# Seven block products for the adapter rows of two mixed-expert layers, and one choice of experts for both token halves

## What was changed

The adapter rows of both layers become one 2 by 2 block problem: rows of the first and of the second layer, by lower and upper half of the features, for both token halves. They are computed by seven block products in a chain of their own (banks HX, HY, HZ, HW), with four sums of the adapter rows (`sum_hs`) and the input sums T1 to T4 that the base output already uses. `choose` runs once for each layer over all eight samples. Both route products run first, in two banks; the order on TensorE, ScalarE and VectorE and the PSUM banks are laid out anew.

```diff
+            def split_hs():                      # ScalarE
+                act.wait_ge(hs_sum, 4)
+                high(HSR[:, 0:2, 0:D], HSF[:, 2:4, 0:D]).then_inc(hs_hi, 1)
+            def seed_h():
+                act.wait_ge(h1_done, 1)
+                high(HY[:, :], HX[:, :]).then_inc(h_seeded, 1)
+            def take_h2():
+                act.wait_ge(h2_done, 1)
+                high(usnap2[:, :], HX[:, :]).then_inc(h2_taken, 1)
...
-            split_a2()
+            split_hs()
+            copy_route(0)
+            copy_z(4)
+            copy_route(1)
             split_ms(S3, S1, 2)
+            seed_h()
             split_ms(S2, S4, 4)
+            take_h2()
+            exp_gap(0)
+            split_a2()
...
+            def sum_hs():                        # VectorE
+                for i, (one, two) in enumerate(((blocks(A2F, 0), blocks(A2F, 2)), (blocks(A2F, 0), blocks(A1F, 0)),
+                                                (blocks(A1F, 0), hs(HSF, 0, 1)), (blocks(A1F, 2), hs(HSF, 2, 1)))):
+                    nc.vector.tensor_tensor(hs(HSF, i, 1), one, two, ALU.subtract).then_inc(hs_sum, 1)
+            def add_h4():
+                nc.vector.tensor_tensor(HW[:, :], HZ[:, :], usnap2[:, :], ALU.add).then_inc(h4_done, 1)
+            def add_h22():
+                nc.vector.tensor_tensor(HZ[:, :], HZ[:, :], usnap3[:, :], ALU.add).then_inc(h22_done, 1)
...
-                for j in range(HS):
+                for j in range(B):
                     last = nc.vector.max(top8[:, j, :], logit[:, j, :])
...
-            choose(1)
-            add_v4(0)
-            gated(0)
-            add_v22(0)
-            gated(1)
-            choose(2)
-            choose(3)
+            add_h4()
+            split_a2()
+            gated(0)
+            split_n1()
+            split_gh(0)
+            add_h22()
+            add_v4(0)
+            gated(1)
+            split_gh(1)
+            add_v22(0)
+            choose(1)
...
             route(0)
-            hidden_1(0)
+            route(1)
             pe.wait_ge(z_copied, ZT)
             logits_1(0)
-            route(1)
-            hidden_1(1)
+            h_product(HX, 0, h_first, *of_x(0, 0), True).then_inc(h1_done, 1)
             logits_1(1)
-            hidden_2(0)
-            hidden_2(1)
+            h_product(HX, 0, h_sum(2), *of_u(T2), False).then_inc(h2_done, 1)
+            h_product(HY, 2, h_first, *of_x(2, 0), False).then_inc(hid_done, 1)
+            h_product(HZ, 0, h_sum(0), *of_u(T1), True).then_inc(h5_done, 1)
+            h_product(HX, 0, h_sum(1), *of_u(T3), False).then_inc(h3_done, 1)
+            h_product(HW, 0, h_sum(3), *of_x(2, 1), False).then_inc(hid_done, 1)
+            h_product(HX, 2, h_second, *of_u(T4), False)
```

More of the change, by code:

```diff
@@ L96, in build @@
         warm = at("warm", 4.59375, [P, 1])
[L97 to L111, removed]
         RB = at("RB", 6.28125, [P, E])
@@ L176, in build @@
         UTL = at("UTL", 202.5, [P, 4, 2, TOK], F32R)
+        A1F = at("A1F", 182.5, [P, KD, P])
+        HSF = at("HSF", 122.5, [P, KD, SN])
+        HSR = at("HSR", 122.5, [P, KD, SN], F32R)
         A2H = at("A2H", 84.5, [P, KD, P], F32R)
@@ L188, in build @@
         GS = ring("GS", 148.5, 2, [P, HS * NB, BLK], F32R, 2)
+        part_l = at("part_l", 152.5, [P, B, E])
+        part_m = at("part_m", 152.75, [P, B, E])
+        logit = at("logit", 153, [P, B, E])
+        top8 = at("top8", 153.25, [P, B, E])
+        top8_i = at("top8_i", 153.5, [P, B, E], U32)
+        top2_f = at("top2_f", 153.75, [P, B, 2])
+        gap = at("gap", 153.8125, [P, B, 1])
+        gap_e = at("gap_e", 153.84375, [P, B, 1])
+        half_sum = at("half_sum", 153.875, [P, B, 1])
+        gate2 = at("gate2", 153.90625, [P, B, 2])
+        onehot = at("onehot", 154, [P, B, 2, E])
+        chosen = at("chosen", 154.5, [P, B, 2, E])
+        gates = at("gates", 155, [P, B, E])
+        gates_t = at("gates_t", 155.25, [P, HALVES * BLK])
+        GTV = at("GTV", 155.5, [P, 2, HALVES * BLK], F32R)
         hid = ring("hid", 176.5, 2, [P, TOK], F32, 2)
@@ L192, in build @@
         GHL = ring("GHL", 192.5, 4, [P, TOK], F32R, 2)
-        route_t = at("route_t", 200.5, [RC, TOK])
+        route_t = at("route_t", 196.5, [RC, HALVES * TOK])
         pair_mask = cst[:, C_PAIR:C_PAIR + HS]
@@ L203, in build @@
         TGU = (PB[3], PB[2])
-        ROUTE, GATET, LOGITS = PB[6], PB[5], PB[4]
-        HID = (PB[7], PB[7], PB[6], PB[7])
+        ROUTE, GATET, LOGITS = (PB[6], PB[7]), PB[5], PB[4]
+        HX, HY, HZ, HW = PB[0:4]
+        HID = (HY, HW, HX, HZ)
         ZB = ((4, 5), (6, 7), (4, 5), (6, 7), (4, 5))
-        CHAIN = ((0, 1, 2, 3), (4, 6, 7, 1))
-        LAST = ((0, 0, 1), (0, 2, 0), (0, 1, 6), (1, 0, 3), (1, 2, 2), (0, 3, 4), (1, 1, 1), (1, 3, 7))
-        END = ((7, slice(0, QT)), (6, slice(QT, TOK)))
+        CHAIN = ((7, 1, 6, 3), (4, 0, 2, 1))
+        LAST = ((0, 0, 1), (0, 2, 7), (0, 1, 0), (1, 0, 3), (1, 2, 6), (0, 3, 4), (1, 1, 1), (1, 3, 2))
+        END = ((2, slice(0, QT)), (0, slice(QT, TOK)))
         def sems(*names):
@@ L223, in build @@
         rt2_hi, rt2_lo, a2_hi, a2_lo, ut_sum, ut_hi, ut_lo = sems("rt2_hi", "rt2_lo", "a2_hi", "a2_lo", "ut_sum", "ut_hi", "ut_lo")
+        hs_sum, hs_hi, hs_lo, h1_done, h_seeded, h5_done, h2_done, h2_taken, h4_done, h3_done, h3_taken, h22_done = sems(
+            "hs_sum", "hs_hi", "hs_lo", "h1_done", "h_seeded", "h5_done", "h2_done", "h2_taken", "h4_done", "h3_done", "h3_taken", "h22_done")
         v1_done, v_seeded, v2_done, v2_taken, v4_done, v3_done, v3_taken, v22_done = sems(
@@ L259, in vw, with hs @@
             return tile[:, k * VN:k * VN + ZN] if k < KD else tile[:, KD * VN:VW]
+        def hs(tile, j, low):
+            return tile[:, 2 * low + j // 2, (j % 2) * QT:(j % 2 + 1) * QT]
         def b_first(c):
@@ L635, in split_sw @@
                 act.wait_ge(sw_in, 16)
+                if q == 3:
+                    high(A1F[:, :, :], s_raw[:, KD * SN:SW].rearrange("p (k m) -> p k m", m=P))
                 high(SWH[:, q * n:(q + 1) * n], s_raw[:, q * n:(q + 1) * n]).then_inc(sw_hi, 1)
@@ L708, in split_a2, with take_h3 @@
             def split_a2():
-                high(A2H[:, :, :], A2F[:, :, :]).then_inc(a2_hi, 1)
+                high(A2H[:, 2:KD, :], A2F[:, 2:KD, :]).then_inc(a2_hi, 1)
+            def split_hs():
[7 more added lines that the diff above has]
+                high(usnap2[:, :], HX[:, :]).then_inc(h2_taken, 1)
+            def take_h3():
+                act.wait_ge(h3_done, 1)
+                high(usnap3[:, :], HX[:, :]).then_inc(h3_taken, 1)
             def split_n1():
@@ L716, in seed_v @@
                 act.wait_ge(v1_done, q + 1)
-                if q:
-                    act.wait_ge(hid_copied, 3)
+                act.wait_ge(hid_copied, 3 if q else 1)
                 high(PB[CHAIN[q][1]][:, :], PB[CHAIN[q][0]][:, :]).then_inc(v_seeded, 1)
@@ L724, in take_v2 @@
                     act.wait_ge(v4_done, q)
+                else:
+                    act.wait_ge(h4_done, 1)
                 high(usnap2[:, :], PB[CHAIN[q][0]][:, :]).then_inc(v2_taken, 1)
@@ L730, in take_v3 @@
                     act.wait_ge(v22_done, q)
+                else:
+                    act.wait_ge(h22_done, 1)
                 high(usnap3[:, :], PB[CHAIN[q][0]][:, :]).then_inc(v3_taken, 1)
@@ L734, in copy_route @@
                 act.wait_ge(route_done, h + 1)
-                if h:
-                    act.wait_ge(logits_done, h)
-                nc.scalar.activation(route_t[:, :], ROUTE[0:RC, :], ACT.Copy).then_inc(route_copied, 1)
+                nc.scalar.activation(route_t[:, half(h)], ROUTE[h][0:RC, :], ACT.Copy).then_inc(route_copied, 1)
             def copy_hid(n):
@@ L764, in _ @@
             split_ms(A12, A22, 0)
+            split_hs()
+            copy_route(0)
+            copy_z(4)
+            copy_route(1)
+            split_ms(S3, S1, 2)
+            seed_h()
+            split_ms(S2, S4, 4)
+            take_h2()
+            exp_gap(0)
             split_a2()
[L766 to L769, removed]
             copy_hid(0)
-            exp_gap(0)
-            copy_route(1)
+            seed_v(0)
             split_n1()
+            take_v2(0)
+            take_h3()
+            split_gh(0)
             copy_hid(1)
[L775 to L778, removed]
+            split_gh(1)
             take_v3(0)
             copy_hid(2)
-            split_gh(1)
-            exp_gap(2)
             copy_hid(3)
-            exp_gap(3)
+            exp_gap(1)
             seed_v(1)
@@ L787, in _ @@
             take_v2(1)
+            split_gh(3)
             take_v3(1)
-            split_gh(3)
         @block.vector
@@ L1132, in split_a2, with blocks, split_hs @@
                 dve.wait_ge(a2_hi, 1)
-                rest(A2L[:, :, :], A2F[:, :, :], A2H[:, :, :]).then_inc(a2_lo, 1)
+                dve.wait_ge(hs_sum, 2)
```

(179 more changed lines are left out.)

## What the kernel has to compute

```python
def _L1_cond_ref(x, language_ids, W, Wr, A, B):
    base = jnp.einsum('btd,od->bto', x, W)
    logits = jnp.einsum('btd,ed->bte', x, Wr) + bias[:, None, :]      # 5.0 on the sample's language
    topw, topi = jax.lax.top_k(logits, TOP_K)
    weights = jax.nn.softmax(topw, axis=-1)
    gates = jnp.sum(jax.nn.one_hot(topi, E) * weights[..., None], axis=-2)
    h = jnp.einsum('btd,erd->bter', x, A)
    return base + SCALING * jnp.einsum('bter,bte,eor->bto', h, gates, B)

def _L1_ffn_ref(x, W_base, b_base, W_router, A, B):
    base = xf @ W_base.T + b_base
    rw, sel = jax.lax.top_k(xf @ W_router.T, TOP_K)
    w = ...                                                           # softmax of the two, on their experts
    h = jnp.einsum('td,erd->ter', xf, A)
    return base + jnp.einsum('ter,te,eor->to', h, w, B) * SCALING

x = x + _L0_ffn_ref(_L0_cond_ref(x, ...), ...)
x = x + _L1_ffn_ref(_L1_cond_ref(x, ...), ...)
```

## Where the time went without the edit

| | before |
|---|---|
| median of runs | 299.5 us |
| profiled execution, its own time | 299.74 us |
| its span | 298.0 us |
| TensorE matmul busy | 293.1 us (98%), 1382 instructions |
| TensorE weight load busy | 242.1 us (81%) |
| VectorE busy | 208.1 us (70%), 410 instructions |
| ScalarE busy | 154.8 us (52%), 282 instructions |
| TensorE's share of the chain that ended last | 86% |

### Its profile

One profiled execution on the slowest core, in us unless ns is written; L12 is line 12 of the kernel. 1 busy time (PEld: TensorE's weight loads), 2 busy tenths in 40 slices (PEclk: granted clock), 3 DMA queues, 4 the chain that ended last, 5 costly groups with the idle time before them and its releaser, 6 DMA issues.

```text
span 298.0 us, 4238 instructions
## 1 busy us (share of the span) xinstructions
PE 293.1 (98%) x1382; PEld 242.1 (81%) x1382; DVE 208.1 (70%) x410; ACT 154.8 (52%) x282; POOL 8.6 (3%) x21
## 2 busy tenths in 40 slices
PE   8999999999999999999999999999999999999996
PEld 6698887888888888888888878878889986788785
DVE  2489899736666665868446778776876959828765
ACT  5379958515464656454455664657424856122210
POOL 1400000000000000000000000000000000000000
PEclk9999999999999999999999999999999999999999
DMA  6836523411322314040112665510000000000015
GB/s 197 243 101 178 173 60 116 146 53 36 107 84 58 112 31 125 18 124 2 52 37 70 233 260 163 228 35 2 0 0 0 3 0 0 2 0 0 1 61 223
DMA packets 13655, 24.84 MB, mean 83 GB/s; under 512 B 3010, under 2 KB 6738, under 8 KB 13250
## 3 DMA queue, kind: packets, MB, share of 16 engines
q1 hardware_dynamic: 12802, 22.24, 22.7%
q0 software_dynamic: 832, 2.33, 3.2%
HBM read 21.29 MB, written 2.10 MB: 78 GB/s over the span
## 4 chain that ended last, share of the span: by engine, by line
PE 86%; DVE 5%; ACT 3%; DMA 2%; issue 2%; SPq 1%; ACTq 0%; DVEq 0%
PE bank L1254 24%; PE bank L1255 23%; PE bank L1256 23%; PE bank L1498 3%; PE bank L1499 3%; PE bank L1274 3%; DMA w_sum<-in_w_gu 2%; PE bank L1327 2%; PE bank L1326 2%; DVE act L877 1%; PE bank L1510 1%; PE bank L1269 1%; PE bank L1349 1%; PE bank L1268 1%; PE bank L1511 1%
## 5 line engine op out<-in xcount | busy, mean ns | idle before, releaser
L1254 PE MATMUL bank<-PH,WSH 128*128 128x512 f32 x88 | 34.7, 395 | 0.7 <-DVE WSL L802 0.4
L1255 PE MATMUL bank<-PL,WSH 128*128 128x512 f32 x88 | 34.5, 392 | 0.0
L1256 PE MATMUL bank<-PH,WSL 128*128 128x512 f32 x88 | 34.3, 390 | 0.0
L1254 PE MATMUL bank<-TXH,WSH 128*128 128x512 f32 x64 | 25.0, 391 | 0.0
L1255 PE MATMUL bank<-TXL,WSH 128*128 128x512 f32 x64 | 25.0, 390 | 0.0
L1256 PE MATMUL bank<-TXH,WSL 128*128 128x512 f32 x64 | 24.9, 389 | 0.0
L1254 PEld LDWEIGHTS bank<-PH,WSH 128*128 128x128 f32 x88 | 16.6, 188 | 4.5 <-issue 1.0
L1256 PEld LDWEIGHTS bank<-PH,WSL 128*128 128x128 f32 x88 | 16.5, 188 | 3.6
L405 ACT ACTIVATE A0H<-act 128x512 fp32r<-128x512 f32 x11 | 6.9, 629 | 23.5 <-DVE act L886 22.0
L468 ACT ACTIVATE sil<-bank 128x512 f32<-128x512 f32 x22 | 12.8, 593 | 11.9 <-PE bank L1274 11.9
L1255 PEld LDWEIGHTS bank<-PL,WSH 128*128 128x128 f32 x88 | 16.6, 189 | 2.7
(11 more groups left out here) (239 smaller groups left out, 758.0 us busy)
## 6 DMA issues: line engine op xcount, KB each, us to landing
wd_raw<-in_w_dn SPq DMA_DIRECT2D x20, 256.0 KB, 2.8
w_raw<-in_w_gu SPq DMA_DIRECT2D x9, 512.0 KB, 3.5
v_raw<-in_l_v SPq DMA_DIRECT2D x1, 1792.0 KB, 8.1
out_t<-XF SPq DMA_DIRECT2D x7, 256.0 KB, 2.2
s_raw<-in_l_s SPq DMA_DIRECT2D x1, 1536.0 KB, 6.2
b_raw<-in_b_gu SPq DMA_DIRECT2D x88, 16.0 KB, 1.6
BGU<-BGU POOLq DMA_DIRECT2D x9, 128.0 KB, 2.2
XF<-in_x SPq DMA_DIRECT2D x4, 256.0 KB, 4.7
```

The costliest lines, as they stand in the source:

```text
L1254: nc.tensor.matmul(bank, wh, mh, start=start, stop=False, skip_group_check=True)
L1255: nc.tensor.matmul(bank, wh, ml, start=False, stop=False, skip_group_check=True)
L1256: return nc.tensor.matmul(bank, wl, mh, start=False, stop=stop, skip_group_check=True)
```

## Expected

The prediction took TensorE's issue of matmuls as the bound: 299.5 us, minus 1.4 for six matmuls, minus 0.3 for the second chain's wait, plus 0.2 for the first logits' wait, gives 298.0 us, range 297.4 to 299.1.

## Timing with the edit

The kernel now needs 0.67% less time.

The changed kernel takes 297.53 us (median of six runs, 297.44 to 297.91), against 299.58 us for the kernel before in the same comparison. The ratio is 0.9933, with a 95% interval of 0.9923 to 0.9943: 2.05 us less, 0.7%. The profiled execution took 297.91 us, with a span of 296.1 us.

A forecast was written before the change was run, and what follows sets the result against it.

The forecast's parts named there:

- What sets the time: Where the change acts, TensorE's issue of matmuls sets the pace, busy in the whole of 250 to 255 us.
- The six matmuls: In the adapter rows of both layers, 42 matmuls replace 48; six fewer at 0.227 us take 1.36 us off the path.
- The waits: Before the second base-output chain, TensorE loses 0.26 us waiting for VectorE to read the logits; most goes, counted as 0.3 us.
- The new wait for the first logits: After the first route copy, the first logits wait for another ScalarE copy, an estimated 0.2 us added.
- The choice of experts: On VectorE, both halves take about 6.0 us to the first half's gates, from 252.7 to 258.7 us.
- The second layer's choice: On VectorE, the second choice has 1.3 us to spare.
- The way to slower: First and third spreads wait 2.7 and 1.4 us if choice scales with width, giving 302.2 us; chance of slower 0.06.

## Afterwards

### Why the prediction was right, and where a term of it was off

**What sets the time.** It was said that TensorE's issue of matmuls sets the pace where the change acts, so that matmuls taken away come off the time in full. That held. From the first matmul of the first layer's router (the first route product) to the last matmul of the kernel it took 50.51 us before and 48.51 us after, 2.00 of the 2.05 us by which the whole kernel went from 299.58 to 297.53 us. The prediction was 298.0 us, so 0.5 us too much; the measured time lies 0.1 us inside the lower end of its range, 297.4 to 299.1 us.

**The six matmuls, the main cause.** Seven block products instead of eight make 42 matmuls of 48, and the prediction priced the six at their start distance, 0.227 us each, 1.36 us. This is the main cause of the gain: the changed kernel with plain products put back, its order kept, took 299.07 us, 1.54 us more than with the seven products, and in the trace the stretch from the first route product to the last matmul was 1.36 us longer. About two thirds of the 2.05 us is this.

**The price is the start distance, not the duration.** Each of these matmuls lasts 0.39 us in the trace, and six would be 2.3 us; their starts lie 0.227 us apart. The Trainium skill, in "TensorE: Matmul & The Clock Gate", section "Step-by-step: what each phase is for", says that the drain of one matmul overlaps the fill of the next, so that a stream costs its columns alone, and gives about 216 ns for 512 columns. The trace agrees with the overlap; its distance is 227 ns, 11 ns more than the page's figure.

**The waits, the term that was too small.** The base output comes from two chains of block products, and TensorE waited at the start of the second one, for VectorE to read the logits. The prediction took back 0.3 us for that wait and charged 0.2 us for a new wait of the first logits on a copy by ScalarE, a balance of 0.1 us gained. Measured it was 0.64 us. Three steps of that sum were off:

- At the start of the second chain TensorE lost 0.26 us, and the next matmul came another 0.10 us late. Both went, 0.36 us instead of 0.3.
- A second wait was missed, for ScalarE's copy of the running sum later in that chain: 0.16 us, with 0.11 us behind it. After the change 0.06 us of the two is left, so 0.21 us went.
- The new wait for the first logits, charged at 0.2 us, did not come. TensorE's last route product and the transposes for the logits behind it start 0.32 us apart after the change (248.00 to 248.32 us); before, the product ahead of those transposes did as well (248.71 to 249.03 us).

The first two make 0.57 us of the 0.64. The rest is small differences in start distance, of which no single one is over 0.1 us. In the kernel before, two of the matmuls that spread the gates over the adapter rows were moved in front of these two waits, and that alone took it from 299.59 to 299.08 us, by 0.43 us in the trace. With the whole new order and the single choice but plain products it took 299.07 us, by 0.64 us in the trace. So order alone gives 0.43 us; how the rest divides between order and single choice was not separated.

**The choice of experts.** The prediction put VectorE's choice for both halves at once at 6.0 us up to the first half's gates, since most of its short operations hardly grow. It started 0.5 us later than said, at 253.16 us, and had the first gates out at about 259.2 us, so 6.0 us, and was through at 259.92. TensorE's first spread of gates started at 260.28 us. The second layer's choice started at 270.83 us and had its first gates out at about 277.1 us, for a spread at 278.26 us: 1.1 us to spare, where 1.3 us was said. A product of gates on 64 elements took 0.22 us, on 128 elements 0.29. The Trainium skill, in "VectorE: DVE Perf Modes", section "The TRN2 errata — SBUF-src ops pay a fixed extra latency per instruction", gives (N + 151) / 0.96 ns for an fp32 tensor_tensor add, which is an estimate of 0.224 and 0.291 us here. The trace agrees.

**The way to slower.** It was said that if the choice grew with its width, TensorE would wait at the first and third spread, up to 302.2 us. It did not grow so: 6.8 us for both halves, where one took 4.9. But the sensitivity was real: with four choices of half the width in the same order the kernel took 302.88 us, and 301.52 us in the one run of four whose clock did not fall, slower than before the change either way. TensorE then waited at the second spread, for a gating that stood behind the second choice, and at the second chain. The merge was not priced in the prediction as a thing that the order needs; the run shows that this order does.

**Not additive.** Leaving six adapter matmuls out of the kernel before, without its new order, gave 298.51 us, 1.08 us less and not 1.36. TensorE then lost 0.62 us waiting for gated rows, which the matmuls had covered, and the 0.36 us that it used to lose at the second chain was gone. The six matmuls were worth the full 1.36 us in the new order, and not in the one of before.

### What to carry to other kernels

In a stretch where TensorE never waits, price a matmul by the distance between starts, and look for all starts that lie further apart than that, also those that come only 0.1 to 0.3 us late and that no list of waits names: the list for this part of the kernel is empty before and after, and they were a third of the gain. Before matmuls are taken out, ask which latency of another engine they cover; after that, the order has to be laid out anew. Short dependent VectorE operations on a few elements were merged with profit here, two halves in 6.8 us instead of 9.7, and that can be what lets a tighter order work.

### What the runs showed of the hardware that was not expected

- **The clock fell after a wait of under 2 us, and that cost 1.6 us.** With four choices TensorE stood still for 1.84 us up to 264.72 us, started again at the full 2.4 GHz, and from 266.18 us its matmuls started 0.43 us apart, granted clock 0.50, which is 1.2 GHz, until about 269.6 us. It was busy again, without a gap, when the clock fell. The Trainium skill names these two levels in "TensorE: Matmul & The Clock Gate", section "What's actually happening", where idleness throttles and activity releases; this trace agrees on the levels. In the same run the wait of 1.27 us up to 276.75 us was followed by no such fall. That the first wait brought the fall is not shown: one of this kernel's four runs, 301.52 us, had no loss of clock at all, and no other trace here has a wait as long in this part.
- **A wait has a tail.** In this part of the kernel before, after each of its two waits, even the one that cost only 0.16 us, the second matmul came about 0.1 us late (0.34 us after the first instead of 0.23 at 282.98 us, 0.33 us at 276.32 us). After the small matmuls of the logits it was the same. What sets it is open: with a gate spread moved in front of the second chain, the first matmul of the chain came only 0.03 us later than usual, and the next still 0.34 us after it (275.78 to 276.12 us).
